# The product with the values ahead of both output products in a chunked cross-attention kernel

**Profiler page.** How to read it: one execution, slowest core, us unless ns; L and a number is a source line. 1 busy time by engine, 2 the same in 40 slices (tenths; PEclk the granted TensorE clock), 3 DMA queues, 4 the chain that set the end, 5 groups by cost and what they waited for, 6 DMA issues and landing times.

```text
span 1939.0 us, 90624 instructions
## 1 busy us (share of the span) xinstructions
PE 1891.7 (98%) x40488; PEld 1608.1 (83%) x40488; DVE 1703.2 (88%) x1577; ACT 1330.1 (69%) x1792; POOL 1504.6 (78%) x1059
## 2 busy tenths in 40 slices
PE   7999999999999999999999999999999999999994
PEld 6888888888888888888888888888888888888882
DVE  4898889899999978998988999888899889989986
ACT  5667667767767766776777677677667767767762
POOL 4677778878888778878777887787778778778874
PEclk9999999999999999999999999999999999999997
DMA  5667778777777767777777777777777777777766
GB/s 171 159 181 215 218 206 224 215 218 223 212 220 222 213 196 217 222 215 215 221 219 212 221 222 214 222 210 215 212 221 219 215 217 216 222 209 222 208 176 195
DMA packets 242882, 409.60 MB, mean 211 GB/s; under 512 B 28992, under 2 KB 94784, under 8 KB 242496
## 3 DMA queue, kind: packets, MB, share of 16 engines
q1 hardware_dynamic: 242496, 403.82, 74.2%
HBM read 168.82 MB, written 67.11 MB: 122 GB/s over the span
## 4 chain that ended last, share of the span: by engine, by line
PE 96%; DVE 1%; issue 1%; ACT 1%; DMA 0%; POOL 0%; SPq 0%; DVEq 0%
PE proj_bank L313 38%; PE proj_bank L370 19%; PE proj_bank L347 19%; PE score_bank L386 11%; PE o_bank L419 9%; DMA b_cols<-b_in 0%; ACT prob L478 0%; ACT score_bank L470 0%; DVE squares L673 0%; SPq L256 0%; POOL prob L557 0%; DVE stats L700 0%; POOL y L575 0%; DMA prob_t<-squares 0%; DVE sums L657 0%
## 5 line engine op out<-in xcount | busy, mean ns | idle before, releaser
L557 POOL TENSOR_TENSOR prob<-prob,recip 128x1024 f32<-128x1024 f32 x256 | 482.0, 1904 | 46.5 <-DVE recip L665 46.5
L575 POOL TENSOR_TENSOR y<-y,x_raw 128x512 f32<-128x512 f32 x256 | 331.5, 1295 | 181.1 <-DVE y L691 181.1
L565 POOL TENSOR_TENSOR ctx_lo<-ctx_raw,ctx_hi 128x512 fp32r<-128x512 f32 x255 | 330.2, 1295 | 171.9 <-ACT ctx_hi L458 159.7
L500 ACT ACTIVATE k_f<-proj_bank,b_cols 128x512 f32<-128x512 f32 x256 | 176.4, 689 | 365.2 <-PE proj_bank L313 365.2
L646 DVE TENSOR_REDUCE row_max<-score_bank 128x32 f32<-128x2048 f32 x128 | 293.4, 2292 | 138.7 <-PE score_bank L386 138.7
L313 PE MATMUL proj_bank<-ctx_hi,w_hi 128*128 128x512 f32 x1024 | 337.1, 410 | 3.0 <-DVE ctx_lo L630 3.0
L313 PE MATMUL proj_bank<-ctx_hi,w_lo 128*128 128x512 f32 x1024 | 322.1, 396 | 0.7 <-issue 0.7
L313 PE MATMUL proj_bank<-ctx_lo,w_hi 128*128 128x512 f32 x1024 | 322.1, 396 | 0.0
L657 DVE TENSOR_REDUCE sums<-prob 128x16 f32<-128x1024 f32 x256 | 309.3, 1209 | 5.0 <-ACT prob L478 5.0
L650 DVE TENSOR_TENSOR prob<-score_bank,row_max 128x2048 f32<-128x2048 f32 x128 | 293.3, 2292 | 4.4
L673 DVE STREAM_TRANSPOSE squares<-prob 128x2048 f32<-128x2048 f32 x128 | 294.6, 2301 | 2.6 <-POOL prob L557 2.6
(11 more groups left out here) (45 smaller groups left out, 3487.1 us busy)
## 6 DMA issues: line engine op xcount, KB each, us to landing
prob_t<-squares SPq DMA_DIRECT2D x1024, 128.0 KB
ctx_raw<-ctx SPq DMA_DIRECT2D x128, 512.0 KB, 4.8
x_raw<-x SPq DMA_DIRECT2D x128, 512.0 KB, 4.8
out<-y SPq DMA_DIRECT2D x128, 512.0 KB, 4.3
mask_all<-mask SPq DMA_DIRECT2D x128, 256.0 KB, 4.2
v_x<-v_f SPq DMA_DIRECT2D x256, 128.0 KB, 3.4
y<-w_in_t SPq DMA_DIRECT2D x1, 768.0 KB, 5.6
y<-w_out_t SPq DMA_DIRECT2D x1, 256.0 KB, 6.7
```

What stands on the lines that cost most here:

```text
L557: pool.tensor_tensor(part, part, half(slots(recip[:, n % 2, :]), i), ALU.mult).then_inc(norm_done, 1)
L565: pool.tensor_tensor(ctx_lo[:, n % 2, :, tokens], ctx_raw[:, n % BLOCKS, :, tokens], ctx_hi[:, n % 2, :, tokens].bitcast(F32), ALU.subtrac ...
L575: pool.tensor_tensor(part, part, x_raw[:, m % 2, f, :], ALU.add).then_inc(added, 1)
```

**Timings so far.**

| | before |
|---|---|
| measured times, us | 1943.25, 1950.19, 1955.95 (median 1950.19) |
| span of the profiled execution, us | 1939.0 (no other time of this execution is given) |
| PE busy, share of the span | 98% |
| VectorE (DVE) busy | 88% |
| GpSimd (POOL) busy | 78% |
| ScalarE (ACT) busy | 69% |
| mean granted TensorE clock | 0.991 of 2.4 GHz |

**Computes.**

```python
qh = proj(ctx, Wq, bq); kh = proj(ctx, Wk, bk); vh = proj(ctx, Wv, bv)   # (N, nc, 64, 8, 32)
scores = jnp.einsum('bnqhd,bnkhd->bnhqk', qh, kh) * scale
scores = scores + jnp.where(km[:, :, None, None, :] > 0, 0.0, NEG)
attn = jax.nn.softmax(scores, axis=-1)
out = jnp.einsum('bnhqk,bnkhd->bnqhd', attn, vh).reshape(N, T, C)
out = (out @ W_out.T + b_out).transpose(0, 2, 1) * masks + x
mu = jnp.mean(out, axis=2, keepdims=True)
var = jnp.mean(jnp.square(out - mu), axis=2, keepdims=True)
return (out - mu) * jax.lax.rsqrt(var + EPS)
```

**Change tried.** In the period of the matmul engine the product of probabilities and values is issued ahead of the first half of the output product, in place of between the two halves. All other engines' programs, all waits, and all buffers are as before.

```diff
@@ -438,8 +438,8 @@
                 project_q(p + 2, 1)
                 if p == -1:
                     output_bias()
+                probs_times_v(p - 1)
                 project_out(p - 2, 0)
-                probs_times_v(p - 1)
                 project_out(p - 2, 1)
                 project_v(p + 2, 0)
                 project_v(p + 2, 1)
```

**Predicted.** The matmul engine, busy 98% of the span, was taken as the bound. Its own sum changes by zero; a likeliest 0.13 us stall in each of 124 periods adds 16 us to 1950, giving 1966 us, range 1946 to 1990.

**Outcome.** New time over old: 0.9952, so close to no change.

| | before | changed |
|---|---|---|
| median of the timed executions, us | 1952.34 (1943.25 to 1961.27, 14 of them) | 1941.72 (1937.93 to 1946.79, 14 of them) |
| span of the profiled execution, us | 1939.0 | 1936.7 (its own time: 1938.55) |

The ratio is 0.9952, with a 95% interval of 0.9935 to 0.9968: the change makes the kernel faster by 0.5%, where 0.8% slower was forecast. In a later set of runs on one chip the ratio was 0.9958 (0.9937 to 0.9979). In the executions that have both, the time is about 1.8 us above the span, so the traced execution of before was quicker than every timed one. The two traces therefore differ by 2.3 us only and show but a part of the 10.6 us between the medians.

The account below looks back on a forecast made before the run.

Parts of the forecast that it names:

- The order alone changes nothing in the engine's own sum: Matmul engine: the product with the values and both output products keep their lengths when reordered, so the sum is zero.
- VectorE waits some 0.85 us for the first output product, and evicts the second half later: VectorE: first output product ends about 1002.45, not 1000.8; second eviction runs 1004.3 to 1005.05, not 1003.84 to 1004.59.
- The second half of the V projection then waits for that eviction: V projection's second half overwrites the bank being evicted: stall of 0.05 to 0.25 us in each of 124 periods, likeliest 0.13.
- a margin of 0.65: Before the V projection's second half: about 0.65 us of slack, shrinking to 0.1 or less after signal and weight load.
- a delay of 0.45: VectorE's own delay of 0.45 us, absorbed by its 1.14 us idle before the next row maximum; the scores do not suffer.
- An earlier product with the values frees nothing: ScalarE reads that product's result only after its own seeding of the score banks, so issuing it earlier gains nothing.
- Really faster needs a gap that goes away, and the listed ones are small: Below 1931 us needs a vanishing gap; listed waits are 5.5, 4.2 and 4.1 us; chance of over 1% faster 0.04.

**Why the prediction was wrong.**

The main cause of the measured 0.5%, as far as the traces tell, is that the matmul engine loses less time to its own instruction fetches. In the old order a fetch that comes late behind data traffic stops it in the middle of the product with the values, for up to 2.60 us, and after the longest stops it runs at half clock (0.5 from 705.6 to 712.5 us in the trace of before, a period of 20.08 us in place of 14.64). In both traces of the changed kernel the stops in the middle of the run are at most 1.06 us, and no half clock follows. With all data traffic in place, the stops of 0.2 us or more come to 4.0 to 14.2 us in four traces of the old order and to 1.1 to 4.9 us in six of the new one, and three of those four have such a half clock between 100 and 1850 us, none of those six (variants counted in both). On one chip, two traces near their kernels' medians have 14.2 us of stops in the old order (with a second buffer for the probabilities, which left the time at a ratio of 1.0001) and 4.9 us in the changed kernel, where the spans differ by 8.9 us. An upper bound for what there is to win was measured: with the loads of the residual x left out after the first two blocks, and nothing changed on the matmul engine, the old order has no stop at all and takes 1927.64 us against 1950.16, 1.26% less. That holds all that these loads cost, not the stops alone. In the eleven executions of before beside it, the six with a mean granted clock under 0.990 took 1949.64 to 1966.32 us, the other five 1938.17 to 1950.16 us; of the changed kernel's 26 executions on record none had a clock under 0.991.

That these stops are fetches is read from the traces: in ten of them (all but the one without the loads of x, which has none) every stop of 0.2 us or more between 100 and 1870 us, 58 in all, ended 1.2 to 1.7 us after the landing of a 16 KB packet of instructions. The packet that ended a stop in the product with the values started 8.1 to 10.5 us after the start of the scores in the old order, and 6.5 to 7.5 us after it in the new one. Seen from the start of the stop, this is from 2.0 us before to 0.3 us after it in the old order, and 1.3 to 2.2 us before it in the new one, so the engine came back earlier. The link from the new order to shorter stops is thus a reading of the traces, and that to the time of the median run an inference. Why the late packets get through earlier in the new order is open. The time of the transfers of probabilities alone does not explain it (held back in the new order, they changed the time by 2.6 us, within the intervals). The place in that product at which a packet ends is a rival that was tested in part only. With the place moved from behind the 111th to behind the 115th matmul in the old order the ratio was 0.9997; with it moved from behind the 118th to behind the 114th in the new order it was 0.9981, on the same chip. On that chip, where before was fastest (1936.22 us) and the changed kernel itself was not run, no kernel with the new order gained more than that 0.2%, so the gain of 0.5% is not shown for every chip.

Point by point:

- **The order alone changes nothing in the engine's own sum.** Held. Both output products took 2.983 us a period after and 2.996 before, the product with the values 1.462 and 1.470.
- **VectorE waits some 0.85 us for the first output product, and evicts the second half later.** Held: 0.78 us, and the second eviction starts 1.80 us behind the first, as worked out.
- **The second half of the V projection then waits for that eviction, 0.05 to 0.25 us a period, likeliest 0.13.** The mechanism held, the size was too large: 0.073 us more between two matmul starts (0.192 in place of 0.119), which in 124 periods is 9 us in place of 16. The median of the whole V projection rose by 0.059 us, from 2.877 to 2.936, which is 7 us. The forecast left 0.20 us between the eviction and the matmul (a margin of 0.65 less a delay of 0.45) and its stall puts the signal and the weight load, which have to fit in there, at 0.25 to 0.45 us; measured, the matmul follows the eviction's end by 0.28 us when it waits for it, and followed it by 0.60 us before. With the second eviction put ahead of VectorE's row sum the gap was gone, and the median fell from 1937.33 to 1931.29 us on the same chip, with ranges that overlap.
- **An earlier product with the values frees nothing.** This step failed. It was argued from ScalarE, which indeed reads the result at the same time. But SyncE, the engine that issues the transfers, also waits for this product, to send the next transposed probabilities over the ones it read. In the old order it still issued them while the scores ran; in the new one it is done before, and the scores took 1.550 us in place of 1.609, 7.3 us in 124 periods. When these transfers were made to be issued during the product with the values, that product took 1.685 us in place of 1.412. By these lengths this gain alone nearly pays for the gap at the V projection.
- **Really faster needs a gap that goes away, and the listed ones are small.** This step failed too, and it hid the main cause. The forecast counted waits for VectorE and for DMA data, and took a matmul engine that is busy for 98% as one without gaps. The same list of waits had a row that it passed over, `PE o_bank L419 <- issue`, with 6.2 us in four stops, the longest 2.6 us. It also took no account of the timed executions, 1943 to 1956 us, lying above a traced span of 1939.0 us by more than the 1.8 us or so that time and span differ by: something that comes and goes cost more in them than in the trace.

So the forecast priced the loss about twice too large and knew of neither of the two gains. The loss of 7 to 9 us at the V projection and the gain of 7 us in the scores nearly cancel: the median period is 14.64 us before and 14.63 us after. What is left to decide the sign are the stops.

**What to carry to other kernels.**

On a matmul engine that is busy for 98%, the "issue" rows in the list of waits (time in which it waited for nothing that the profile shows) deserve a look: a burst of 128 small matmuls and their weight loads uses up 256 instructions in 1.41 us, a fetch that came late behind data traffic stopped it for up to 2.60 us here, and the longest stops cost the clock as well. When the timed executions spread or lie above the trace, less or better timed data traffic may be worth more than any order of the work: leaving out a sixth of the bytes (337.75 MB in place of 403.82) gave 1.26% here, the change of order 0.5%, on different chips. When a step is moved, follow every engine that waits for it, the one that only issues transfers too, and check a bank's next user down to a tenth of a microsecond.

**What the runs showed of the hardware.**

- The matmul engine went on 1.2 to 1.7 us after the landing of a 16 KB packet of instructions, and such a packet took 0.9 to 1.8 us to move as a rule. By these figures a packet that starts only when the engine needs it costs 2.1 us or more, an estimate. In the stop of 2.60 us the packet started 0.31 us after the engine stood, and the engine went on 2.30 us later.
- A burst of small matmuls is slower while SyncE issues transfers of the probabilities: 1.685 us in place of 1.412 for 128 matmuls on tiles of 64 by 32. In the trace of before the scores, also 128 small matmuls, took 1.70 us on average, from their first start to their last end, where the last such transfer was issued in the first 1.2 us after their start, and 1.61 us where it came later. Whether it is the issuing or the moving of data was not separated.
- Of the 58 stops, the four longest, of 2.07 to 2.60 us, were each followed by a stretch of 3.4 to 6.9 us at a granted clock of 0.5, and no other was.
- A wait that the profile lists nowhere, since each one is under a tenth of a microsecond, went away with an edit (VectorE's second eviction ahead of its row sum) that took 6 us off the median.
